# Placing head rows over 128 rows instead of 32, and a score loop that goes unit by unit

**Profile.** How to read it: one execution, slowest core, us unless ns; L and a number is a source line. 1 busy time by engine, 2 the same in 40 slices (tenths; PEclk the granted TensorE clock), 3 DMA queues, 4 the chain that set the end, 5 groups by cost and what they waited for, 6 DMA issues and landing times.

```text
span 386.7 us, 7006 instructions; the slowest of 8 cores (377.4 to 386.7 us)
## 1 busy us (share of the span) xinstructions
PE 342.2 (88%) x2716; PEld 220.2 (57%) x2716; DVE 265.3 (69%) x439; ACT 204.5 (53%) x433; POOL 84.6 (22%) x139
## 2 busy tenths in 40 slices
PE   8899999999999999999999986536985799999692
PEld 5458454454445545454445443325764799999591
DVE  0654268889898988888896023467646678888756
ACT  3361567878787887878787841130542022333321
POOL 1003100444443333000000021350005114533103
PEclk9655559999999999999999996585798689999987
DMA  7391000000000000000000050087000000000000
GB/s 160 106 285 81 1 0 3 1 3 3 3 3 2 3 1 3 3 1 3 3 1 2 3 108 3 0 190 140 5 3 2 1 0 2 0 3 3 0 0 14
DMA packets 7863, 11.06 MB, mean 29 GB/s; under 512 B 1555, under 2 KB 6675, under 8 KB 7318
## 3 DMA queue, kind: packets, MB, share of 16 engines
q1 hardware_dynamic: 7296, 9.20, 9.9%
q0 software_dynamic: 384, 1.05, 1.2%
q10 hardware_dynamic: 150, 0.36, 0.3%
HBM read 7.14 MB, written 0.13 MB: 19 GB/s over the span
## 4 chain that ended last, share of the span: by engine, by line
PE 70%; ACT 11%; DVE 9%; DMA 5%; issue 3%; SPq 1%; POOL 1%; POOLq 0%; DVEq 0%; ACTq 0%
PE ps_lo L647 17%; PE ps_lo L635 16%; ACT probs L1112 8%; PE ps_hi L613 3%; PE ps_hi L935 3%; PE ps_hi L937 3%; PE ps_hi L936 3%; DMA w<-w_in 2%; PE ps_lo L548 2%; PE ps_lo L935 2%; PE ps_lo L549 2%; PE ps_lo L937 2%; PE ps_lo L936 2%; DMA k_rep<-qk_p 1%; PE ps_hi L824 1%
## 5 line engine op out<-in xcount | busy, mean ns | idle before, releaser
L1258 DVE TENSOR_REDUCE mx<-ps_hi 128x2 f32<-128x1024 f32 x128 | 151.0, 1221 | 39.4 <-PE ps_hi L613 37.9
L1112 ACT ACTIVATE probs<-ps_lo 128x512 f32<-128x512 f32 x256 | 134.1, 605 | 32.6 <-PE ps_lo L635 32.6
L635 PE MATMUL ps_lo<-q,k 64*128 64x512 f32 x256 | 89.7, 483 | 4.1 <-ACT q L1051 0.9
L647 PE MATMUL ps_lo<-probs,v_all 128*32 128x256 f32 x1024 | 70.6, 389 | 0.0
L635 PEld LDWEIGHTS ps_lo<-q,k 64*128 64x128 f32 x256 | 36.7, 188 | 57.7 <-ACT probs L1112 42.8
L613 PE MATMUL ps_hi<-k,q 64*128 64x512 f32 x256 | 59.6, 443 | 0.0
L647 PEld LDWEIGHTS ps_lo<-probs,v_all 128*32 128x32 f32 x1024 | 26.3, 109 | 27.9 <-ACT probs L1112 11.1
L613 PEld LDWEIGHTS ps_hi<-k,q 64*128 64x128 f32 x256 | 31.3, 202 | 6.0 <-issue 4.1
L1454 DVE SCALAR_TENSOR_TENSOR tok<-ps_hi,w_rt,tok 128x256 f32<-128x256 f32 (+1 forms) x64 | 29.0, 509 | 6.2 <-PE ps_hi L937 5.5
L444 POOL TENSOR_SCALAR mx_parts<-mx_whole 128x8 fp32r<-128x8 f32 x16 | 3.7, 233 | 130.3 <-DVE mx_whole L1265 65.9
L935 PE MATMUL ps_hi<-w_hi,op_hi 128*128 128x256 f32 (+1 forms) x84 | 25.7, 306 | 0.0
(11 more groups left out here) (274 smaller groups left out, 454.6 us busy)
## 6 DMA issues: line engine op xcount, KB each, us to landing
w_raw<-w_exp SPq DMA_DIRECT2D x4, 1024.0 KB, 12.0
q_rep<-qk_p SPq DMA_DIRECT2D x12, 128.0 KB, 5.1
k_rep<-qk_p POOLq DMA_DIRECT2D x8, 128.0 KB, 4.4
x0T<-x_t SPq DMA_DIRECT2D x2, 256.0 KB, 4.3
q<-mrow SPq DMA_DIRECT2D x32, 4.0 KB
q_rep<-seg_rows SPq DMA_DIRECT2D x2, 256.0 KB, 4.5
k_rep<-seg_rows SPq DMA_DIRECT2D x2, 256.0 KB, 5.0
k_rep<-qk_p SPq DMA_DIRECT2D x4, 128.0 KB, 5.3
```

Of the source, the lines that this page charges most:

```text
L635: pe.matmul(score0_bank(n, s), k0[rows, k_at:k_at + P], q0[rows, q_at:q_at + QN], start=True, stop=True, tile_position=(s * BAND, 0)).then ...
L647: mm = pe.matmul(o_bank()[32 * r:32 * r + 32, 0:OW], v_all[:, at:at + 32], probs[:, n % P_RING, r * OW:(r + 1) * OW], start=(kb == 0), sto ...
L1112: act.activation(probs[:, n % P_RING, a * QN:(a + 1) * QN], score0_bank(n, a), ACT.Exp).then_inc(s0_free, 1)
L1258: dve.reduce_max(mx0[:, j % 2, c, :, i], max0_banks(m).rearrange("p (h n) -> p h n", h=2), AX_X).then_inc(max0_done, 1)
```

**Starting point.**

| what | us |
|---|---|
| median of 3 runs (384.99 to 388.18) | 385.51 |
| the profiled execution's own time | 388.89 |
| its span on the slowest core, core 6 | 386.7 |
| spans of the 8 cores | 377.4 to 386.7 |
| first placement, first score product (core 6) | 11.34, 48.44 |
| last score product starts | 224.9 |

**Computes.**

```python
x = layernorm(x + attention_alibi(x))     # 16 heads of 8, 4 KV heads; scores + slope * position; softmax
x = layernorm(x + fft_mix(x))             # products with cos and sin matrices here
x = layernorm(x + segment_attention(x))
x = layernorm(x + moe_attention(x))       # 16 experts
# the part that the change touches, all of it in float32:
attn = einsum('bhqd,bhkd->bhqk', q, k) * 8 ** -0.5 + slopes[None, :, None, None] * rel
out = einsum('bhqk,bhkd->bhqd', softmax(attn, -1), v)
```

**Patch.**

- The 0/1 matrices exist once for each group of heads, multiplied with a column that is 1 on the group's 32 rows and 0 elsewhere (VectorE makes the first, GpSimd the other three). A placement contracts over all 128 rows; the rows of other groups meet zeros.
- The loop issues one unit at a time: both scores, one maxima pair, one outputs. ScalarE copies the heads out after the second exponential of the second unit of each job throughout.
- One product of ones (128 columns) stands ahead of each of maxima 2 to 6, into the bank that the maxima then overwrite.

```diff
@@ -52,6 +52,8 @@
 W_FIRST = 2 * P
 W_PLACE = W_FIRST + G * DH
 W_MORE = W_PLACE + 5 * P
+W_GROUP = W_MORE + PAIRS + 1
+W_END = W_GROUP + G
 PLACED = 6 * G
 WARM = 9
 P_RING = 6
@@ -122,7 +124,7 @@
         sim_sb, sim_n, sim_sq = sb("sim_sb", [P, E]), sb("sim_n", [P, E]), sb("sim_sq", [P, E])
         gate_sb, rank_sb, half = sb("gate_sb", [P, E]), sb("rank_sb", [P, E]), sb("half", [P, E])
         early = ExitStack()
-        w0, place = sb("w0", [P, W_MORE + PAIRS + 1], F32, early), sb("place", [P, 5 * P], F32R, early)
+        w0, place = sb("w0", [P, W_END], F32, early), sb("place", [P, G * 5 * P], F32R, early)
         rows3, rows_r = sb("rows3", [3, S + P], F32, early), sb("rows_r", [3, S + P], F32R, early)
         early.close()
         w_hi = sb("w_hi", [P, E * (W3 + D)], F32R)
@@ -411,6 +413,11 @@
             fill(v_all[:], 0.0)
             pool.wait_ge(const_set, 3)
             fill(v_all.rearrange("p (n c) -> p n c", c=32)[:, :, DH:DH + 1], 1.0)
+
+            pool.wait_ge(ld_more, 16)
+            for g in range(1, G):
+                pool.tensor_scalar(place[:, g * 5 * P:(g + 1) * 5 * P], w0[:, W_PLACE:W_MORE],
+                                   w0[:, W_GROUP + g:W_GROUP + g + 1], None, ALU.mult).then_inc(place_rest, 1)
 
             pool.wait_ge(ld_small, 7 * 16)
             pool.tensor_tensor(sim_sq[:], sim_sb[:], sim_sb[:], ALU.mult).then_inc(sim_sq_set, 1)
@@ -541,15 +548,17 @@
 
             def place_rows(n):
                 g, b, a = placement(n)
-                dst, at, rows = placed_bank(n), slice(a * QN, (a + 1) * QN), slice(g * STRIP, (g + 1) * STRIP)
+                dst, at, first = placed_bank(n), slice(a * QN, (a + 1) * QN), g * 5 * P
                 if b is None:
-                    mm = pe.matmul(dst, place[rows, 4 * P:5 * P], kk[rows, at], start=True, stop=True)
+                    mm = pe.matmul(dst, place[:, first + 4 * P:first + 5 * P], kk[:, at], start=True, stop=True)
                 else:
-                    pe.matmul(dst, place[rows, b * P:(b + 1) * P], q_hi[rows, at], start=True, stop=False)
-                    mm = pe.matmul(dst, place[rows, (2 + b) * P:(3 + b) * P], q_lo[rows, at], start=False, stop=True)
+                    hi, lo = first + b * P, first + (2 + b) * P
+                    pe.matmul(dst, place[:, hi:hi + P], q_hi[:, at], start=True, stop=False)
+                    mm = pe.matmul(dst, place[:, lo:lo + P], q_lo[:, at], start=False, stop=True)
                 mm.then_inc(placed_ps, 1)
 
             def place_group(g):
+                pe.wait_ge(place_rest, g)
                 for n in range(4 * g, 4 * g + 4):
                     if n == 5:
                         pe.wait_ge(placed_dve, 1)
@@ -606,6 +615,8 @@
                     pe.wait_ge(placed_act, placed(PLACED - 1))
                 if m >= 2:
                     pe.wait_ge(max0_done, m - 1)
+                if 2 <= m < 7:
+                    keep_warm(max0_banks(m), 1)
                 q_at = (2 * g + b) * S + a * QN + i * P
                 k_at = g * S + c * QN
                 for s in range(2):
@@ -709,9 +720,12 @@
                                        start=True, stop=True, tile_position=(0, KSEG * odd))
                 mm.then_inc(v1_ps, 1)
 
+            def keep_warm(dst, count):
+                for _ in range(count):
+                    pe.matmul(dst[:, 0:P], ones[:], ones[:], start=True, stop=True)
+
             pe.wait_ge(const_set, 1)
-            for _ in range(WARM):
-                pe.matmul(o_bank()[:, 0:P], ones[:], ones[:], start=True, stop=True)
+            keep_warm(o_bank(), WARM)
             pe.wait_ge(ld_w0, 16)
             pe.wait_ge(ld_x[0], 16)
             q_product(0)
@@ -731,33 +745,22 @@
             maxima(1)
             pe.wait_ge(ld_more, 16)
 
-            for n in range(-AHEAD, NU + 2, 2):
-                work, ahead = 0 <= n < NU, n + AHEAD < NU
-                if work:
+            for n in range(-AHEAD, NU + 2):
+                if 0 <= n < NU:
                     scores(n, 0)
                     scores(n, 1)
-                if ahead and n > -AHEAD:
+                if 2 - AHEAD <= n < NU - AHEAD:
                     maxima(n + AHEAD)
-                elif n >= 2 and not ahead:
+                if n >= 2:
                     outputs0(n - 2)
-                if work:
-                    scores(n + 1, 0)
-                if ahead and n > -AHEAD:
-                    maxima(n + 1 + AHEAD)
-                if work:
-                    scores(n + 1, 1)
-                if ahead and n >= 2:
-                    outputs0(n - 2)
-                if n >= 2:
-                    outputs0(n - 1)
-                j = (n + 4) // KB
-                if -AHEAD <= n < -AHEAD + 6:
+                j, k = (n + 3) // KB, n - (NU - AHEAD)
+                if n % 2 and n < 6 - AHEAD:
                     place_group((n + AHEAD) // 2 + 1)
-                if n == -6:
+                if n == -5:
                     values0()
                     dft_first()
                     sim_norms()
-                if n == -4:
+                if n == -3:
                     pe.wait_ge(sim_root, 1)
                     place_rows(16)
                     dft_second()
@@ -767,26 +770,25 @@
                     dft_third()
                     pe.wait_ge(placed_act, placed(17))
                     place_rows(19)
-                if n >= -4 and n % KB == 4 and j < JOBS:
+                if n >= -3 and n % KB == 5 and j < JOBS:
                     max_T(j)
-                if n == -4:
+                if n == -3:
                     pe.wait_ge(placed_act, placed(18))
                     place_rows(20)
                     pe.wait_ge(dft_c_sb, 1)
                     place_rows(21)
-                if n == -2:
+                if n == -1:
                     pe.wait_ge(placed_act, placed(19))
                     place_rows(22)
                     pe.wait_ge(placed_act, placed(20))
                     place_rows(23)
-                k = n - (NU - AHEAD)
-                if k in (0, 2):
+                if k in (1, 3):
                     heads_T(k // 2, 0)
-                elif k == 4:
+                elif k == 5:
                     att_T(0)
-                elif k == 8:
+                elif k == 9:
                     project_T0(0)
-                elif k == 10:
+                elif k == 11:
                     u_products(0)
             for f in range(NQ):
                 heads_T(f, 1)
@@ -1112,7 +1114,7 @@
                     act.activation(probs[:, n % P_RING, a * QN:(a + 1) * QN], score0_bank(n, a),
                                    ACT.Exp).then_inc(s0_free, 1)
 
-                    if n > KB and (n % KB, a) == ((2, 0) if n - n % KB < NU - AHEAD - 2 else (1, 1)):
+                    if n > KB and (n % KB, a) == (1, 1):
                         heads_out(n // KB - 1)
                 if n % KB == 5 and n // KB + 1 < H:
                     max_row(n // KB + 1)
@@ -1244,7 +1246,8 @@
             dve.wait_ge(ld_rows0, 16)
             dve.tensor_copy(rows_r[:], rows3[:]).then_inc(rows_set, 1)
             dve.wait_ge(ld_more, 16)
-            dve.tensor_copy(place[:], w0[:, W_PLACE:W_MORE]).then_inc(place_set, 1)
+            dve.tensor_scalar(place[:, 0:5 * P], w0[:, W_PLACE:W_MORE], w0[:, W_GROUP:W_GROUP + 1], None,
+                              ALU.mult).then_inc(place_set, 1)
             q_second(0)
             k_second(0)
             dve.wait_ge(placed_ps, 2)
@@ -1528,7 +1531,7 @@
     start = 2.0 ** -0.5
     slope = np.array([start * start ** i for i in range(H)], np.float32)
     first = (slope.view(np.uint32) & np.uint32(0xFFFFF000)).view(np.float32)
-    more = np.zeros((P, 5 * P + PAIRS + 1), np.float32)
+    more = np.zeros((P, 5 * P + PAIRS + 1 + G), np.float32)
     for g in range(G):
         for s in range(2):
             for r in range(DH):
@@ -1545,6 +1548,7 @@
                 more[s * BAND + BIAS0, 5 * P + 2 * g + b] = first[head]
                 more[s * BAND + BIAS0 + 1, 5 * P + 2 * g + b] = slope[head] - first[head]
         more[g * STRIP + DH:g * STRIP + 2 * DH, 5 * P + PAIRS] = -1.0
+        more[g * STRIP:(g + 1) * STRIP, 5 * P + PAIRS + 1 + g] = 1.0
     rows01 = np.zeros((2, 2 * DH, QN), np.uint16)
     rows01[1, 0, :KN] = rows01[1, DH, KN:] = 0x3F80
     return {"ident": np.eye(P, dtype=np.float32), "c_cos": np.cos(angle).astype(np.float32),
```

More of the change, by code:

```diff
@@ L206, in build @@
         ld_x, ld_we = [sem(f"ld_x{n}") for n in range(NQ)], [sem(f"ld_we{n}") for n in range(4)]
-        const_set, place_set, rows_set, w1_scaled, wk_set = (
-            sem(n) for n in ("const_set", "place_set", "rows_set", "w1_scaled", "wk_set"))
+        const_set, place_set, place_rest, rows_set, w1_scaled, wk_set = (
+            sem(n) for n in ("const_set", "place_set", "place_rest", "rows_set", "w1_scaled", "wk_set"))
         dft_a, dft_a_sb, dft_m, dft_m_sb, dft_c, dft_c_sb = (
```

**Effect.** The edit saved 4.6% of the run time.

The changed kernel takes 368.54 us (median of 4 runs, 368.06 to 369.34) against 386.23 us of the kernel before in the same comparison (384.99 to 388.18). The ratio is 0.954, with a 95% interval of 0.9493 to 0.9586: 17.7 us less.

What follows compares the result with a forecast made beforehand. TensorE at half clock was taken to bound the kernel up to the first score product, then ScalarE there; in the loop, ScalarE's waits lengthened pairs. 10 + 3 + 5 - 4 - 1 = 13 us less: 372.5 us, between 363 and 382.

Steps and rivals of the forecast that it cites:

- TensorE sets the pace ahead of the loop, at 1.2 GHz, and rows bring the clock back: Up to the first score product at 48.4 us: 128-row placements should restore 2.4 GHz some microseconds after 15 us.
- 10 us ahead of the loop: Before the first score product: 35 us of products need some 18 at full clock, ScalarE some 24; 10 us saved.
- 3 us in the first units: First units of the loop, at half clock until 57 us before the change: 3 us saved.
- 4 us given back because the clock would fall again: Deducted from the savings: TensorE will wait for ScalarE and may lose the clock again, 4 us.
- 5 us from the order of the loop: In the loop, issuing unit by unit: 1.30 us for a unit instead of 1.34, 5 us over some 120 units.
- The ones cost 1 us: The five products of ones were taken to add 1 us.
- The sum of 13 us: Whole kernel: 10 + 3 + 5 - 4 - 1 = 13 us less.

**Why the prediction was right, and by how much it was short.**

**Main cause.** Placements that occupy 128 rows of TensorE's array instead of 32 gave the full clock (2.4 GHz) back ahead of the loop of units, and this is 11.5 to 13.7 of the 17.7 us. With only these put back on 32 rows the changed kernel took 382.26 us instead of 368.54; with only these changed in the kernel before, it took 374.56 instead of 387.16; and without the ones the changed kernel took 368.65 us with 128 rows and 380.11 with 32. The rest of the gain is the order of the loop: with the loop in pairs put back alone the kernel took 374.17 us. Why occupied rows count for the clock no run shows, only that they do.

- *TensorE sets the pace ahead of the loop, at 1.2 GHz, and rows bring the clock back: right.* Before, TensorE was busy for practically every microsecond of the placements and yet at 0.50. On core 3 the clock was still 1.00 from 10 to 15 us, and then fell to 0.50 by 17.5 us in the midst of 32-row placements and maxima, with 0.07 us of idle time since 10 us (the windows stand in the last section); so the gap of 2.2 us ahead of the first placement, which I named for core 6, is not needed for it. After the change every core is at 0.91 or more between 15 and 17.5 us. A product over 128 rows costs no more than one over 32: at full clock the two products of a placement start 0.23 us apart over 32 rows (core 3 before, 14.60 and 14.83 us) and 0.23 to 0.24 us over 128. The Trainium skill, page "TensorE: Matmul & The Clock Gate", Part 1, says that the gate follows how busy the engine has been, and half rate is what is left without activity. The trace agrees only if busy is not read as the profile's busy time: that was 5.00 of 5 us at 0.50 with 32 rows. The Trainium skill, the same page, section "Why this matters for your kernels", says that a single product over 32 rows takes as long as one over 128; the trace agrees, with the 0.23 us above.
- *10 us ahead of the loop: right.* The first score product moved by 8.8 us (median of the cores) with all of the change, and by 10.0 us with the placements alone; these executions differ in how many cores lost the clock for a while between 12.5 and 15 us, five and four of the eight (and one with the loop in pairs put back, where the first score product came at 36.0 us). On core 4 of the changed kernel, which stayed at 1.00, the first score product followed the first placement after 26.0 us (10.09 to 36.1), where I had reckoned some 24 for ScalarE. What sets the pace there afterwards was only half foreseen: besides ScalarE it is GpSimd, whose raising to a power takes 2.94 us, delays the parts of the maxima and leaves TensorE idle for 1.63 us on core 2; it stands in the chain of waits of every core.
- *3 us in the first units: 1.8 us.* That is what the loop in pairs gained from the placements alone (176.2 to 174.4 us).
- *4 us given back because the clock would fall again: this term was too large.* It fell again on some cores only. Core 2, at 0.50 to 0.55 from 35 to 45 us, had its first score product 1.5 us later than the median core and a loop 1.6 us longer (168.7 against 167.1). As the time is that of the slowest core, this costs 2.7 us against the median core (366.3 and 363.65 us). But in the profiled execution of the kernel before the slowest core lay further behind the median (386.7 and 381.4), so that against it nothing was given back.
- *5 us from the order of the loop: right in kind, too small.* The runs that differ in nothing else have loops of 174.4 and 167.1 us, 7.3 less. I compared 1.30 us for a unit with the 1.34 of a stretch that holds no product for the transposed maxima. Over a whole job of 8 units the chain of waits runs from 156.90 to 167.78 us before, 1.36 us for a unit, and from 131.70 to 142.07 after, which is 1.296. The whole loops divided by their 128 units give 1.36 (with the pairs put back) and 1.31. The forecast of the new unit was right, and the old one was understated.
- *Why units beat pairs.* In the pair, the fourth score product needs a bank that an exponential frees. In the kernel with the pair loop put back it starts at 144.50 us; the last pair of maxima products starts at some 144.07, and by the usual 0.24 us from one pair of starts to the next it could have started at 144.31: a wait of 0.19. The 2.67 us of the pair less that wait are 2.48, and two short units take 2.46. The chain of waits names it: before, it goes through ScalarE's exponentials for 19.4% of a stretch of the loop (150 to 175 us), after the change it stays on TensorE (130 to 160 us). The chain before, and under it the chain after:

```profile
154.03 0.47 PE ps_lo L635
154.51 0.04 issue
154.55 0.61 ACT probs L1112
155.16 0.04 issue
155.20 0.50 PE ps_lo L635
155.70 1.00 PE ps_lo L647 x16
```

```profile
132.36 0.57 PE ps_lo L658 x8
132.93 0.43 PE ps_lo L646 x2
133.37 0.23 PE ps_hi L624 x2
133.60 0.57 PE ps_lo L658 x8
```

  That the wait is the whole difference is not shown: 0.19 us in each of 64 pairs would be 12 us of loop, and 7.3 were measured. In the loop unit by unit two of the eight units of a job take 1.42 and 1.43 us instead of 1.23 to 1.30, as seen in the job from 131.70 us, which takes part of it back. When one outputs group was moved into the wait, the pair stayed at 2.69 us: 0.11 us of the wait was filled, and two outputs groups of 8 products took 0.14 us more than one of 16.
- *The ones cost 1 us: not seen.* Without them the ratio is 0.9533 instead of 0.954, and the interval is some 2 us to either side, so that 1 us could hide in it. They hold TensorE for 0.31 to 0.42 us each on core 2 (from 17.45 to 24 us), 1.8 us for the five. With 32-row placements, at half clock, they take 0.72 us each, and the kernel took 382.26 us with them and 380.11 without; that they cost something there is likely, but the intervals of the two ratios overlap.
- *The sum of 13 us was 4.7 us short.* Ahead of the loop it had 10 - 4 - 1 = 5 us, and 8.8 were measured: the give-back of 4 us is the term that was mis-sized. In the loop it had 5 + 3 = 8 us, and 9.1 were measured: 7.3 instead of 5 for the order, 1.8 instead of 3 for the first units. That the two misses in the loop partly cancel is luck.

**What to carry to other kernels.**

Where TensorE shows as fully busy at half clock, look at how many rows its products occupy: filling a short contraction with zeros cost no time per product and gave the clock back here, worth 12.6 us of 387, because TensorE set the pace in that stretch. In a loop, look for a product that stands alone and whose bank is freed by an exponential of products issued just before it; giving every unit the same order without such a product was worth 7.3 us of loop here. But check each buffer that a moved group opens, since moving one group by one place cost 11 us. Compare the rates of two loops only over their whole period, including what happens once in it.

**What the runs showed that I had not expected.**

- The clock fell on a core with TensorE busy practically without a break: core 3 of the kernel before, 1.00 up to 15 us, 0.83 from 15 to 17.5 and 0.50 from 17.5 us on, TensorE busy for 14.93 of the 15 us from 10 to 25:

```profile
10.00:15.00 5.00, 4.93 (x18) 2.35 (x16) 4.07 (x6) 3.26 (x7) 0.00 (x0) 1.00 0.76 67
15.00:17.50 2.50, 2.50 (x11) 1.65 (x10) 2.14 (x3) 2.48 (x6) 0.21 (x1) 0.83 0.93 358
17.50:20.00 2.50, 2.50 (x8) 1.25 (x7) 1.72 (x3) 1.33 (x3) 0.00 (x0) 0.50 1.04 406
```

- With 128-row placements the cores differ by what came before them. The idle times ahead of the first placement were 0.41, 0.97 and 1.32 us on cores 4, 3 and 6, which stayed at 1.00 up to 20 us; after idle times of 1.44 to 2.04 us the other five fell to 0.50 to 0.56 in the window from 12.5 to 15 us and came back between 15 and 17.5 (means of 0.91 to 1.00). With the placements alone and with the loop in pairs the cores divide in the same way. With 32-row placements the clock had fallen to 0.50 by 20 us on every core, whatever the gap. No run varied this gap by itself.
- Turns between kinds of product are not free. A maxima group follows a score group of two products after 0.34 us, but the outputs follow a score product that stands alone only after 0.43, and 16 output products in one group take 1.00 us where two groups of 8 take 1.14.
